# Two transformer-like layers on one core: the written-out order of all steps is given anew, and the filler matmuls of the head and the tail are left out

## The chip, the core and the metric

One core of a Trainium2 chip runs the whole program. The metric is the time of one execution on the device, in microseconds. Engines: TensorE (PE) multiplies matrices, VectorE (DVE), ScalarE (ACT) and GpSimd (POOL) work on elements, SyncE (SP) issues the DMAs. Each has its own queue of instructions and works in order; between engines there are semaphores.

## What is computed

Sixteen sequences of 256 tokens with 128 channels go through two layers. Of the reference only the frame is shown:

```python
x = L0_attn_hidden_states
xn = _layernorm(x)
x = x + _L0_attn_ref(xn, Wq, Wk, Wv, Wo) + _L0_ffn_ref(xn, W_fc, W_proj)
xn = _layernorm(x)
x = x + _L1_attn_ref(xn, ...) + _L1_ffn_ref(xn, w_freq_real, w_freq_imag, bias)
return x
```

`_L0_attn_ref` is causal attention with rotary embedding (16 heads of 64, 4 of keys and values), `_L0_ffn_ref` a squared-relu network whose output goes through five steps of a spiking neuron. `_L1_attn_ref` is a block with a scan over time (wkv), a gate, a second layernorm and a squared-relu network with a gate; `_L1_ffn_ref` is a product in the frequency domain, here one matrix.

## The kernel before

The 16 sequences are worked on in 8 chunks of 512 columns (two sequences each). The work of a chunk is cut into named steps, and each engine has a list of the steps in the order in which it issues them. The lists come from tables of places (LAGS, EACH_SEQUENCE, EACH_CHUNK, HEAD, TAIL, lines 69 to 140): each step has a number, its place in time counted in units of attention, and `steps_of` (line 188) sorts each engine's steps by it. So the tables set the order alone; what waits for what is set by semaphores in the code of each step, and no place can change a result.

A chunk has 24 units of attention (two sequences, two query tiles, two groups of keys, two lanes). Per unit u: `score` (PE, for two units at once, line 598), `top` (DVE, maximum), `exps` (ACT, exponentials and their sums), `rden` (DVE, reciprocal), `norm` (POOL, product), `turn` (PE, four transposes, L629), `copy` (ACT), `weigh` (PE, product with the values, L647) and `leave` (ACT). `score` of unit u waits for the exps of unit u-1, `turn` for norm and for the copy two units before.

Steps of layer 0, per sequence (/0, /1): `ln`, `lna`, `xnT` (layernorm and transpose), `rope0` to `rope4` (keys and queries: PE, DVE L1027 and L1028, POOL, then `weave` on SP, four DMAs each, line 505), `V`, `fc0`, `fc1`, `y`. Steps of a chunk: `lif`, `xadd`, `att0`, `att1`, `x1` close layer 0; then layer 1: `x1t`, `x1s`, `x1n`, `zhT`, `zT` (transpose, layernorm), `diff`, `mix` (L1051), `k`, `v`, `r`, `wkv0` to `wkv7` (the scan and its quotient, ending in rwkv), `x2` (PE, L729 and L731; the second matmul waits for rwkv), `x2t`, `x2s`, `x2n`, `gT` (second layernorm), `gmix`, `kk0` to `kk3`, `gr`, `kv0`, `kv1`, `fx`, `fin`. All that goes through PE and is not attention shares three banks (`w_bank`) in turn: a use waits for the reader of the use three before it (`open_bank`, line 544).

The work is a software pipeline over the chunks: while chunk c is in attention, chunk c-1 is in the first half of layer 1 and chunk c-2 in the second. There is a head (start), the chunks 0 and 1, a loop over the chunks 2 to 6 ("middle"), chunk 7 ("last") and a tail. In the tail most steps are cut into the two sequences, @0 and @1.

`warm0` to `warm7` are filler: `keep_warm` (line 560) issues as many products of the unit matrix with itself as WARM says, into a score bank that nobody reads. warm6 and warm7 stand in the head, the others in the tail. Each product shows as two instructions at L564.

Of the kernel before, what the change touches and what calls it, by code (L numbers as in the profile page):

```python
# [43 lines left out]
for b_ in range(NB):  # L44
    for t_ in range(2):
        for g_ in range(2):
# [30 lines left out]
    PE: {"xnT": 2.11, "rope0": 2.95, "rope1": 3.13, "rope2": 5.27, "V": 5.89, "rope3": 6.14, "fc0": 7.5,  # L77
          "rope4": 7.97, "fc1": 9.75, "y": 10.56},
    ACTS: {"lna": 0.89, "xnT": 1.54, "V": 5.25, "fc0": 6.95, "fc1": 8.57, "y": 11.13},
    DVE: {"ln": 0.16, "xnT": 2, "rope0": 3.61, "rope1": 4.59, "rope2": 5.95, "rope3": 6.97, "rope4": 8.17},  # L80
    POOL: {"ln": 0.14, "rope0": 3.96, "rope1": 4.59, "rope2": 7.16, "rope3": 7.17, "fc0": 7.17, "rope4": 8.22,
          "fc1": 9.75},
# [1195 lines left out]
```

## Time and profile before

| what | before |
|---|---|
| runs, us | 732.97, 730.88, 731.57; median 731.57 |
| profiled execution, us | 733.5 |
| its span, first to last instruction, us | 731.7 |
| mean granted TensorE clock, share of full | 0.981 |
| PE busy in the span | 677.4 us, 93% |
| ACT, DVE, POOL busy | 504.9 (69%), 497.3 (68%), 484.6 (66%) |

Times in the profile count from the start of the span. A busy PE is not PE at its peak: the ends of matmuls are modelled, and neighbours overlap. What ended an idle time is inferred from semaphores. In the rows by stretch a row has the stretch, its length, then the busy time of PE, PEld (weight loads), DVE, ACT and POOL with the number of instructions, the mean granted clock as a share of full, the busy share of the DMA engines and GB/s. In the timelines a row is a run of like instructions: start, length, engine, line, operation, output<-inputs, shapes, count.

### The profile page before, as it was taken

How to read it: one execution, taken by the hardware profiler on the slowest of the kernel's cores; microseconds unless marked ns; L12 is line 12 of the kernel's file. 1: busy time of each engine (PE TensorE's matmuls, PEld its weight loads, DVE VectorE, ACT ScalarE, POOL GpSimd, SP SyncE). 2: the span in 40 equal slices, each digit the busy share in tenths (PEclk: the TensorE clock that was granted, in tenths of full speed). 3: DMA queues.
4: the chain of work that ended last, by engine and by line, in shares of the span. 5: the costliest groups of instructions: out<-in, count | busy, mean ns of one | idle time of the engine just before them, and what ended most of it. 6: DMA issues, size and time to landing. Idle time of an engine off the chain costs nothing. (4 is left out here: it accounts for less than half of the span.)

```text
span 731.7 us, 15238 instructions
## 1 busy us (share of the span) xinstructions
PE 677.4 (93%) x4416; PEld 472.1 (65%) x4416; DVE 497.3 (68%) x1211; ACT 504.9 (69%) x1619; POOL 484.6 (66%) x476
## 2 busy tenths in 40 slices
...
DMA packets 35464, 31.51 MB, mean 43 GB/s; under 512 B 6112, under 2 KB 32480, under 8 KB 35424
## 3 DMA queue, kind: packets, MB, share of 16 engines
...
q8 instruction: 19, 0.31, 0.2%
...
## 5 line engine op out<-in xcount | busy, mean ns | idle before, releaser
L1171 POOL TENSOR_TENSOR probs<-probs,rden 128x512 f32<-128x512 f32 x192 | 205.6, 1080 | 110.0 <-DVE rden L1010 109.6
L793 ACT ACTIVATE probs<-s_bank,negmax 128x256 f32<-128x256 f32 (+1 forms) x512 | 207.7, 426 | 49.6 <-DVE negmax L953 49.6
L953 DVE TENSOR_REDUCE negmax<-s_bank 128x2 f32<-128x512 f32 (+1 forms) x192 | 123.4, 684 | 110.5 <-PE s_bank L617 110.5
L809 ACT ACTIVATE probsT<-t_bank 128x512 f32<-128x512 f32 x192 | 113.5, 617 | 40.1 <-PE t_bank L629 40.1
L612 PE MATMUL s_bank<-k_rot,q_rot 64*128 64x256 f32 (+1 forms) x1024 | 112.3, 350 | 10.2 <-ACT probs L793 6.3
L629 PE MATMUL t_bank<-ident,probs 128*128 128x128 f32 x768 | 114.4, 276 | 4.9 <-POOL probs L1171 4.8
L612 PEld LDWEIGHTS s_bank<-k_rot,q_rot 64*128 64x128 f32 x1024 | 77.6, 192 | 62.4 <-issue 44.1
L1178 POOL TENSOR_TENSOR direct<-direct,crossed 128x512 f32<-128x512 f32 x80 | 101.9, 1283 | 21.0 <-DVE crossed L1028 20.7
L629 PEld LDWEIGHTS t_bank<-ident,probs 128*128 128x128 f32 x768 | 90.4, 141 | 34.9 <-issue 16.7
L793 ACT ACTIVATION_READ_ACCUMULATOR probs<-s_bank,negmax 128x1 f32 x512 | 108.6, 212 | 0.0
L647 PE MATMUL o_bank<-probsT,v_sb 128*64 128x256 f32 (+1 forms) x640 | 104.6, 440 | 0.0
L1027 DVE TENSOR_TENSOR direct<-w_bank,rot 128x512 f32<-128x512 f32 x80 | 54.2, 678 | 22.8 <-PE w_bank L574 21.9
L1156 POOL TENSOR_TENSOR small<-small,m_half 128x2 f32<-128x2 f32 (+2 forms) x34 | 39.9, 1173 | 43.8 <-DVE small L940 43.1
L594 PE MATMUL w_bank<-o_T,wo 128*128 128x256 f32 x256 | 59.1, 380 | 0.1
L647 PEld LDWEIGHTS o_bank<-probsT,v_sb 128*64 128x64 f32 x640 | 37.7, 137 | 29.7 <-issue 14.7
L818 ACT ACTIVATE o_T<-o_bank 128x512 f32<-128x512 f32 x64 | 39.0, 610 | 22.9 <-PE o_bank L647 22.8
L1028 DVE TENSOR_TENSOR crossed<-w_bank,rot 128x512 f32<-128x512 f32 x80 | 54.3, 679 | 0.0
L594 PEld LDWEIGHTS w_bank<-o_T,wo 128*128 128x128 f32 x256 | 47.5, 190 | 6.7 <-issue 0.3
L1218 POOL TENSOR_TENSOR hid<-hid 128x512 f32<-128x512 f32 (+1 forms) x36 | 36.6, 1021 | 16.9 <-ACT hid L898 16.9
L617 PE MATMUL s_bank<-maskb,identb 128*128 128x256 bf16 (+1 forms) x192 | 45.4, 318 | 0.0
L572 PE MATMUL w_bank<-xnT,wq_upper 128*128 128x256 f32 x128 | 42.6, 333 | 0.0
L1010 DVE RECIPROCAL rden<-den 128x2 f32<-128x2 f32 (+1 forms) x192 | 28.1, 159 | 20.5 <-ACT probs L793 19.2
...
## 6 DMA issues: line engine op xcount, KB each, us to landing
q_rot<-direct SPq DMA_DIRECT2D x256, 64.0 KB, 2.0
...
```

Source lines behind the costliest of these rows:

```text
L594: ins = mm(w[:, cols], lhsT[:, f, :], rhs[:, f, cols], start=(f == 0), stop=(f == n - 1))
L612: mm(s_bank[(u + lane) % S_BUFS][:, i * nk:(i + 1) * nk], q, k_rot[rows, G, b * S:b * S + nk], start=(i == 0), stop=False, skip_group_chec ...
L617: mm(diag, identb[:], maskb[:].unsqueeze(1).broadcast_to([P, n, P]), start=False, stop=True, skip_group_check=True).then_inc(s_done, 1)
L629: ins = tr(t_bank[u % T_BUFS][:, dst * P:(dst + 1) * P], probs[:, u % P_BUFS, src * P:(src + 1) * P], W["ident"][:])
L647: ins = mm(o_bank[lane * D:lane * D + D, at * P:at * P + n], v_sb[:, b * 2 + kt, head:head + D], probsT[:, (u - 1 + lane) % PT_BUFS, kt * ...
L793: ins = act_fn(p[:, i, :], s[:, i, :], ACT.Exp, bias=negmax[:, u % S_BUFS, i:i + 1], accum_out=den[:, u % P_BUFS, i:i + 1])
L809: act_fn(probsT[:, u % PT_BUFS, :], t_bank[u % T_BUFS][:], ACT.Copy).then_inc(pt_done, 1)
L953: nc.vector.tensor_reduce(negmax[:, u % S_BUFS, 0:n], heads(s_bank[u % S_BUFS], n), AX_X, ALU.max, negate=True).then_inc(negmax_done, 1)
L1027: tt(direct[i % NR][:], w, W["rot"][:, 0, :].unsqueeze(1).broadcast_to([P, 2, S]), ALU.mult).then_inc(rope_prod, 1)
L1028: tt(crossed[i % 2][:, ::-1, :], w, W["rot"][:, 1:3, :], ALU.mult).then_inc(rope_prod, 1)
L1171: tt(p, p, rden[:, u % P_BUFS, 0:n].unsqueeze(2).broadcast_to([P, n, 512 // n]), ALU.mult).then_inc(normed_p, 1)
L1178: tt(direct[i % NR][:], direct[i % NR][:], crossed[i % 2][:], ALU.add).then_inc(rope_done, 2)
```

## The change

Every table of places gets new numbers, and the steps warm0 to warm7 have no place any more, so none is issued (WARM stays, unused). The code of the steps is the same. Extracts of the diff:

```diff
-    PE: {"weigh": (-2.92, 5.005, 4.93, 3.51), "score": (0.01, 0.01, 0.01, 0.01), "turn": (3.08, 2.33, 2.99, 2.91)},
-    ACTS: {"exps": (-0.05, -0.56, 0.14, -0.63), "copy": (3.02, 2.02, 2.59, 2.53), "leave": (14.28, 4.2, 10.83, 3.65)},
-    DVE: {"top": (-0, -1, 0.64, -0.33), "rden": (1.31, 1.15, 1.79, 0.83)},
-    POOL: {"norm": (0.43, 0.85, 1.53, 1.04)},
+    PE: {"weigh": (-3.31, 5.005, 5.005, 3.37), "score": (0.01, 0.01, 0.01, 0.01), "turn": (3.29, 2.54, 2.99, 2.72)},
+    ACTS: {"exps": (-0.11, -0.8, 0.1, -0.82), "copy": (2.47, 1.68, 2.27, 2.41), "leave": (12.28, 4.51, 8.54, 3.28)},
+    DVE: {"top": (-0.11, -1.06, 0.44, -0.55), "rden": (0.86, 0.82, 1.6, 0.84)},
+    POOL: {"norm": (0.55, 1.01, 1.34, 0.85)},
...
-    PE: {"att0/0": 24.32, "att1/0": 24.91, "att0/1": 30.07, "att1/1": 30.28, "x1t": 32.57, "zhT": 37.92,
-          "zT": 40.16, "k": 42.2, "v": 45.31, "r": 45.93, "my": 46.26, "x2": 52.15, "x2t": 53.26, "gT": 57.78,
-          "kk0": 59.82, "kk1": 60.37, "kk2": 61.93, "gr": 61.99, "kk3": 63.07, "kv0": 64.37, "kv1": 64.85},
-    ACTS: {"x1t": 31.99, "x1n": 35.59, "zhT": 37.5, "zT": 39.96, "v": 44.97, "wkv2": 45.97, "r": 47.27,
-          "x2": 51.35, "x2t": 51.59, "x2n": 54.26, "gT": 58, "kk0": 58.71, "kk1": 59.95, "kk2": 61.85, "gr": 61.85,
-          "kk3": 62.36},
...
+    PE: {"att0/0": 24.85, "att1/0": 24.98, "att0/1": 30.47, "att1/1": 31.35, "x1t": 32.26, "zhT": 36.54,
+          "zT": 40.15, "k": 42.81, "v": 45.75, "r": 45.81, "my": 46.17, "x2": 51.65, "x2t": 52.84, "gT": 57.48,
+          "kk0": 59.36, "kk1": 60.43, "kk2": 61.27, "gr": 61.95, "kk3": 62.7, "kv0": 64.75, "kv1": 65.06},
+    ACTS: {"x1t": 31.65, "x1n": 35.43, "zhT": 36.28, "zT": 40.05, "v": 45.36, "wkv2": 45.67, "r": 46.7,
+          "x2": 51.48, "x2t": 51.9, "x2n": 52.95, "gT": 58.09, "kk0": 59.26, "kk1": 59.72, "kk2": 61.46,
+          "gr": 61.47, "kk3": 62.24},
...
-    PE: {"xnT/0": -10.95, "rope0/0": -6.58, "rope1/0": -6.02, "V/0": -4.84, "rope2/0": -4.77, "rope3/0": -4.73,
-          "rope4/0": -3.45, "warm6": -0.54, "warm7": -0.31, "fc0/0": 0.37, "fc1/0": 1.83, "y/0": 6.22,
-          "dft0": 7.57, "dft1": 8.12, "dft2": 13.29},
...
-    DVE: {"ln/0": -18.39, "cut0": -13.85, "cut1": -9.98, "xnT/0": -9.72, "rope0/0": -8.1, "rope1/0": -7.39,
-          "rope2/0": -4.83, "rope3/0": -4.71, "rope4/0": -2.96, "cut2": -2.47, "cut3": -1.21},
...
-    SP: {"load0": -11.35, "load1": 2.73, "load3": 4.29, "load4": 13.47, "load2": 18},
...
+    PE: {"xnT/0": -9.72, "rope0/0": -9.1, "rope1/0": -5, "rope2/0": -4.04, "rope3/0": -3.05, "V/0": -3.04,
+          "rope4/0": -2.98, "fc0/0": 0.97, "fc1/0": 1.59, "y/0": 4.01, "dft0": 7.11, "dft1": 9.87, "dft2": 10.21},
...
+    DVE: {"ln/0": -18.5, "cut0": -13.45, "xnT/0": -12, "cut1": -10.24, "rope0/0": -6.16, "rope1/0": -3.77,
+          "rope2/0": -3.29, "rope3/0": -2.97, "cut2": -2.91, "rope4/0": -0.13, "cut3": -0.04},
...
+    SP: {"load0": -12.81, "load1": 2.79, "load3": 4.74, "load4": 11.54, "load2": 17.12},
...
-    PE: {"x1t@0": 2.96, "x2": 3.89, "x2t": 4.88, "x1t@1": 7.16, "gT": 8.84, "warm0": 9.5, "zT@0": 11.83,
-          "zhT@0": 14.02, "kk0": 14.76, "kk1": 15.72, "kk2": 17.47, "kk3": 19, "warm1": 19.36, "zT@1": 19.9,
-          "zhT@1": 19.95, "v@0": 19.95, "k@0": 22.47, "r@0": 23.48, "gr": 23.66, "kv0": 23.71, "kv1": 23.83,
-          "k@1": 23.88, "my@0": 24.57, "v@1": 24.59, "r@1": 25.2, "warm2": 25.69, "x2@0": 27.35, "my@1": 27.91,
-          "x2t@0": 29, "x2@1": 30.65, "warm3": 31.42, "x2t@1": 33.57, "gT@0": 34.52, "warm4": 34.59,
-          "kk0@0": 38.09, "gT@1": 39.92, "kk1@0": 40.05, "kk2@0": 40.94, "kk3@0": 41.16, "kk0@1": 41.82,
-          "kk1@1": 43.71, "gr@0": 44.32, "kv0@0": 45.39, "kv1@0": 46.09, "warm5": 46.42, "kk2@1": 46.56,
...
-    DVE: {"wkv6": 0.56, "wkv5": 1.27, "wkv7": 2.53, "x2s": 5.09, "x1s@0": 7.07, "x1s@1": 10.25, "gmix": 13.46,
-          "mix@0": 13.62, "wkv0@0": 13.64, "wkv1@0": 15.3, "wkv3@0": 21.76, "kv1": 23.59, "mix@1": 23.83,
-          "wkv0@1": 23.85, "wkv1@1": 24.58, "fin": 24.79, "wkv4@0": 25.91, "wkv6@0": 26.19, "wkv5@0": 26.95,
-          "my@0": 26.99, "wkv7@0": 27.22, "wkv3@1": 27.39, "wkv4@1": 27.79, "my@1": 28.41, "wkv5@1": 28.93,
-          "x2s@0": 29.44, "wkv6@1": 30.99, "wkv7@1": 32.47, "x2s@1": 33.95, "gmix@0": 36.67, "gmix@1": 45.67,
-          "kv1@0": 47.82, "fin@0": 48.85, "kv1@1": 50.04, "fin@1": 58.12},
...
+    PE: {"x1t@0": 4.27, "x2": 4.48, "x2t": 5.54, "gT": 9.01, "x1t@1": 9.42, "zhT@0": 15.16, "zT@0": 15.49,
+          "kk0": 15.54, "kk1": 17.31, "kk2": 17.49, "zhT@1": 19.59, "kk3": 20.05, "zT@1": 20.78, "k@0": 20.83,
+          "v@0": 21.93, "r@0": 23.12, "gr": 23.55, "kv0": 23.6, "kv1": 24.35, "k@1": 24.43, "my@0": 25.07,
+          "v@1": 25.26, "r@1": 25.52, "x2@0": 26.22, "x2t@0": 29.13, "my@1": 29.83, "x2@1": 31.79, "x2t@1": 35.08,
+          "gT@0": 35.64, "kk0@0": 36.58, "kk1@0": 37.37, "gT@1": 39.49, "kk2@0": 40.22, "kk3@0": 40.77,
+          "kk0@1": 41.23, "gr@0": 42.59, "kk1@1": 43.91, "kk2@1": 44.73, "kv0@0": 46.02, "kv1@0": 46.27,
...
+    DVE: {"wkv6": 0.71, "wkv5": 0.93, "wkv7": 2.52, "x1s@0": 4.07, "x2s": 4.43, "gmix": 9.08, "x1s@1": 11.5,
+          "mix@0": 13.9, "wkv0@0": 14.26, "wkv1@0": 19.57, "mix@1": 21.64, "wkv3@0": 21.94, "kv1": 24.57,
+          "wkv0@1": 24.83, "fin": 24.89, "wkv4@0": 25.14, "wkv5@0": 25.18, "wkv1@1": 26.84, "wkv6@0": 27.03,
+          "my@0": 27.2, "wkv7@0": 27.5, "wkv3@1": 27.7, "wkv4@1": 28.78, "wkv6@1": 29.23, "x2s@0": 30.14,
+          "my@1": 30.75, "wkv5@1": 32.13, "wkv7@1": 33.42, "x2s@1": 34.5, "gmix@0": 36.35, "gmix@1": 46.31,
...
-WARM = {"warm0": 24, "warm1": 2, "warm2": 13, "warm3": 15, "warm4": 2, "warm5": 1, "warm6": 11, "warm7": 15}
+WARM = {"warm0": 10, "warm1": 1, "warm2": 8, "warm3": 7, "warm4": 8, "warm5": 1, "warm6": 3, "warm7": 1}
```

Sorted, the places give these lists ([-1] and [-2] belong to chunks before the one in attention, [1] to the one after):

```text
middle, PE, before
score0 att0/0[-1] att1/0[-1] turn22[-1] turn23[-1] weigh21[-1] score2 xnT/1 weigh23[-1] rope0/1 turn0 rope1/1 turn1
score4 x2[-2] turn2 x2t[-2] rope2/1 turn3 V/1 weigh1 score6 att0/1[-1] rope3/1 att1/1[-1] turn4 fc0/1 turn5 rope4/1
weigh3 score8 x1t[-1] turn6 fc1/1 gT[-2] turn7 weigh5 score10 weigh7 y/1 turn8 kk0[-2] turn9 score12 kk1[-2] turn10
turn11 zhT[-1] weigh9 kk2[-2] gr[-2] score14 xnT/0[1] weigh11 rope0/0[1] kk3[-2] turn12 rope1/0[1] turn13 score16
zT[-1] kv0[-2] kv1[-2] turn14 rope2/0[1] turn15 V/0[1] weigh13 score18 rope3/0[1] k[-1] turn16 fc0/0[1] turn17
rope4/0[1] weigh15 score20 turn18 v[-1] fc1/0[1] turn19 weigh17 r[-1] score22 my[-1] weigh19 y/0[1] turn20 turn21
middle, PE, after
score0 att0/0[-1] att1/0[-1] turn22[-1] turn23[-1] weigh21[-1] score2 xnT/1 weigh23[-1] rope0/1 rope1/1 turn0 turn1
x2[-2] score4 x2t[-2] rope2/1 turn2 V/1 turn3 weigh1 score6 att0/1[-1] rope3/1 turn4 att1/1[-1] fc0/1 turn5 rope4/1
weigh3 score8 x1t[-1] turn6 gT[-2] fc1/1 turn7 weigh5 score10 weigh7 turn8 y/1 kk0[-2] turn9 score12 kk1[-2] zhT[-1]
turn10 kk2[-2] turn11 gr[-2] weigh9 score14 xnT/0[1] weigh11 kk3[-2] rope0/0[1] rope1/0[1] turn12 turn13 score16
zT[-1] kv0[-2] rope2/0[1] kv1[-2] turn14 V/0[1] turn15 weigh13 score18 rope3/0[1] k[-1] turn16 fc0/0[1] turn17
rope4/0[1] weigh15 score20 turn18 fc1/0[1] turn19 v[-1] r[-1] weigh17 score22 my[-1] weigh19 turn20 y/0[1] turn21
middle, ACT, before
exps1 copy22[-1] lna/1 copy23[-1] xnT/1 exps2 exps3 leave23[-1] copy0 copy1 x2[-2] x2t[-2] exps4 exps5 copy2 copy3
leave1 V/1 exps6 x2n[-2] exps7 copy4 fc0/1 leave3 copy5 x1t[-1] exps8 exps9 fc1/1 copy6 copy7 gT[-2] exps10 exps11
copy8 leave7 kk0[-2] y/1 copy9 x1n[-1] exps12 kk1[-2] exps13 copy10 lna/0[1] zhT[-1] copy11 xnT/0[1] kk2[-2] gr[-2]
exps14 kk3[-2] exps15 leave11 copy12 copy13 zT[-1] exps16 exps17 copy14 copy15 leave13 V/0[1] exps18 exps19 copy16
fc0/0[1] leave15 copy17 exps20 exps21 fc1/0[1] copy18 v[-1] copy19 wkv2[-1] exps22 exps23 copy20 leave19 y/0[1] r[-1]
copy21 exps0[1]
middle, ACT, after
exps1 copy22[-1] lna/1 copy23[-1] xnT/1 exps2 exps3 leave23[-1] copy0 copy1 x2[-2] x2t[-2] exps4 exps5 copy2 copy3
x2n[-2] leave1 V/1 exps6 exps7 copy4 fc0/1 copy5 leave3 x1t[-1] exps8 exps9 copy6 fc1/1 copy7 gT[-2] exps10 exps11
copy8 leave7 y/1 kk0[-2] copy9 x1n[-1] kk1[-2] exps12 exps13 copy10 zhT[-1] lna/0[1] copy11 kk2[-2] gr[-2] xnT/0[1]
exps14 exps15 kk3[-2] leave11 copy12 copy13 zT[-1] exps16 exps17 copy14 copy15 leave13 V/0[1] exps18 exps19 copy16
fc0/0[1] copy17 leave15 exps20 exps21 copy18 fc1/0[1] v[-1] copy19 wkv2[-1] exps22 exps23 copy20 leave19 y/0[1] r[-1]
copy21 exps0[1]
tail, PE, before
att0/0[-1] att1/0[-1] turn22[-1] turn23[-1] weigh21[-1] weigh23[-1] x1t@0[-1] x2[-2] x2t[-2] att0/1[-1] att1/1[-1]
x1t@1 gT[-2] warm0[-1] zT@0[-1] zhT@0[-1] kk0[-2] kk1[-2] kk2[-2] kk3[-2] warm1[-1] zT@1 zhT@1 v@0[-1] k@0[-1] r@0[-1]
gr[-2] kv0[-2] kv1[-2] k@1 my@0[-1] v@1 r@1 warm2[-1] x2@0[-1] my@1 x2t@0[-1] x2@1 warm3[-1] x2t@1 gT@0[-1] warm4[-1]
kk0@0[-1] gT@1 kk1@0[-1] kk2@0[-1] kk3@0[-1] kk0@1 kk1@1 gr@0[-1] kv0@0[-1] kv1@0[-1] warm5[-1] kk2@1 gr@1 kk3@1 kv0@1
kv1@1
tail, PE, after
att0/0[-1] att1/0[-1] turn22[-1] turn23[-1] weigh21[-1] weigh23[-1] x1t@0[-1] x2[-2] x2t[-2] att0/1[-1] att1/1[-1]
gT[-2] x1t@1 zhT@0[-1] zT@0[-1] kk0[-2] kk1[-2] kk2[-2] zhT@1 kk3[-2] zT@1 k@0[-1] v@0[-1] r@0[-1] gr[-2] kv0[-2]
kv1[-2] k@1 my@0[-1] v@1 r@1 x2@0[-1] x2t@0[-1] my@1 x2@1 x2t@1 gT@0[-1] kk0@0[-1] kk1@0[-1] gT@1 kk2@0[-1] kk3@0[-1]
kk0@1 gr@0[-1] kk1@1 kk2@1 kv0@0[-1] kv1@0[-1] kk3@1 gr@1 kv0@1 kv1@1
```

On DVE in the loop rden0 goes behind x1/0 and wkv6, rden1 ahead of top2, rden13 ahead of top14, lif1 ahead of kv1, xadd ahead of rden17, x1/1 behind rden7, fin behind rden21; top0 and top1 go from the loop's start to its end. On POOL wkv4 goes ahead of norm0, rope0/1 ahead of norm3, x2s ahead of norm4, norm4 ahead of rope1/1, rope2/1 ahead of fx, norm12 ahead of kk1, kk3 ahead of norm14, norm16 ahead of rope1/0, norm18, fc0/0 and norm19 ahead of rope3/0; norm23 goes from the start to the end. In the head DVE does xnT/0 ahead of cut1, cut2 ahead of rope4/0 and cut3 (the split of wfc) behind top0 and top1; PE does V/0 behind rope3/0; SP issues load1 and load3 behind the weaves of rope0/1 and rope1/1, load4 ahead of the next ln/0 and load2 ahead of rope2/0. In the tail POOL does x1s@0 ahead of x2s, and fx@0 ahead of wkv4@1; DVE does gmix ahead of x1s@1, x1s@0 ahead of x2s and kv1@1 ahead of fin@0.

## Rows read from the trace of the kernel before

**Rows 1.** Busy time by stretch: two chunks, a middle pass and a part, last chunk, tail and a part.
```profile
22.66:94.27 71.61, 63.12 (x453) 47.10 (x453) 38.34 (x94) 47.75 (x175) 44.93 (x44) 0.90 0.31 84
94.27:169.56 75.29, 71.64 (x497) 51.70 (x497) 49.60 (x123) 55.95 (x188) 46.54 (x45) 0.95 0.16 43
333.31:415.19 81.88, 80.21 (x527) 54.65 (x527) 60.53 (x146) 62.47 (x201) 60.25 (x57) 1.00 0.16 42
372.03:386.76 14.73, 14.01 (x94) 8.12 (x93) 9.04 (x25) 14.50 (x48) 10.90 (x12) 1.00 0.00 0
578.93:650.60 71.67, 69.20 (x449) 45.42 (x448) 48.49 (x119) 55.37 (x185) 47.67 (x46) 1.00 0.08 20
650.60:731.70 81.10, 59.25 (x303) 42.03 (x300) 44.59 (x116) 30.38 (x69) 36.69 (x46) 0.95 0.03 10
717.20:720.60 3.40, 3.11 (x9) 2.29 (x9) 1.09 (x2) 1.84 (x5) 2.05 (x4) 0.50 0.00 0
```

**Rows 2.** PE's timeline in one middle pass; in brackets idle time before, and releaser.
```profile
348.13 1.02 PE L731 MATMUL w_bank<-rwkv,a_wo 128*128 128x512 f32 x2
348.99 0.60 PE L629 MATMUL t_bank<-ident,probs 128*128 128x128 f32 x4
349.99 0.65 PE L557 MATMUL w_bank<-ident,x_sb 128*128 128x128 f32 x4 [0.40 <-ACT x_sb L886]
...
376.77 0.66 PE L629 MATMUL t_bank<-ident,probs 128*128 128x128 f32 x4 [0.34 <-POOL probs L1171]
...
380.87 1.16 PE L612 MATMUL s_bank<-k_rot,q_rot 64*128 64x128 f32 x16
...
382.87 0.41 PE L557 MATMUL w_bank<-ident,x_tok 128*128 128x128 f32 x2 [0.31 <-ACT h_pad L868]
...
388.20 1.13 PE L612 MATMUL s_bank<-k_rot,q_rot 64*128 64x256 f32 x8 [0.26 <-ACT probs L793]
```

**Rows 3.** ACT's timeline in the same pass.
```profile
372.03 0.60 ACT L809 ACTIVATE probsT<-t_bank 128x512 f32<-128x512 f32 x1 [0.83 <-PE t_bank L629]
...
380.58 0.23 ACT L793 ACTIVATION_READ_ACCUMULATOR probs<-s_bank,negmax 128x1 f32 x1
...
381.92 0.81 ACT L868 ACTIVATE h_pad<-w_bank,vecs 128x512 f32<-128x512 f32 x1
...
386.16 0.60 ACT L898 ACTIVATE hid<-w_bank 128x512 f32<-128x512 f32 x1
```

**Rows 4.** DVE's timeline in the same pass.
```profile
384.16 3.62 DVE L1051 SCALAR_TENSOR_TENSOR mixed<-diff,vecs,h_pad 128x512 f32<-128x512 f32 x3
...
388.36 0.67 DVE L1028 TENSOR_TENSOR crossed<-w_bank,rot 128x512 f32<-128x512 f32 x1
```

**Rows 5.** PE's timeline in the second chunk.
```profile
137.80 2.08 PE L612 MATMUL s_bank<-k_rot,q_rot 64*128 64x128 f32 x16 [2.87 <-ACT probs L793]
```

**Rows 6.** Timelines of PE, then DVE, in the head.
```profile
15.64 5.97 PE L564 MATMUL s_bank<-ident 128*128 128x128 f32 x52
...
28.25 2.08 PE L612 MATMUL s_bank<-k_rot,q_rot 64*128 64x128 f32 x16 [2.47 <-DMA q_rot<-direct]
...
33.67 0.69 PE L557 MATMUL w_bank<-ident,x_tok 128*128 128x128 f32 x2 [2.37 <-ACT x_tok L782]
...
18.71 1.51 DVE L982 CAST wfc_upper<-o_T 128x512 fp32r<-128x512 f32 x1
```

**Rows 7.** Timelines of PE, then ACT, in the tail.
```profile
673.22 5.52 PE L564 MATMUL s_bank<-ident 128*128 128x128 f32 x48
...
707.31 1.22 PE L731 MATMUL w_bank<-rwkv,a_wo 128*128 128x256 f32 x2 [4.22 <-DVE rwkv L1109]
708.32 4.49 PE L564 MATMUL s_bank<-ident 128*128 128x128 f32 x30
712.65 0.38 PE L557 MATMUL w_bank<-ident,x_sb 128*128 128x128 f32 x2
...
726.59 1.99 PE L594 MATMUL w_bank<-hid,f_wv 128*128 128x256 f32 x8 [1.16 <-POOL hid L1218]
...
708.56 0.38 ACT L886 ACTIVATE x_sb<-w_bank 128x256 f32<-128x256 f32 x1 [5.49 <-PE w_bank L731]
```

More of the change, by code:

```diff
@@ L76 @@
 EACH_SEQUENCE = {
[L77 to L82, printed above, removed]
```

34 lines of the change are left out of this document (20 added, 14 removed), and 23 rows, old and new, of the table TAIL.

## The prediction

> **What bounds the kernel now.** Read the stretches first [rows 1]: one pass of the middle loop takes 81.88 us and TensorE (PE) is busy for 80.21 of it at full clock, while DVE, ACT and POOL are near 60. Five such passes are more than half of the span, so there only PE's own waits can be won. The first two chunks (71.61 and 75.29) and the tail (81.10) are looser: PE is busy 63.12, 71.64 and 59.25, and the mean granted clock is 0.90, 0.95 and 0.95.
>
> Next, PE's timeline inside one pass [rows 2]. It shows where PE stands. Back-to-back steps overlap in these rows by some 0.16 (the L731 row ends at 349.15, the next starts at 348.99), so an idle of 0.40 means 0.56 lost. Four places stand out: x2t waits 0.40 for ACT's copy of x2, turn11 0.34 for POOL's norm, xnT/0 0.31 for ACT, score16 0.26 for ACT's exps15. Together 1.31, with the overlaps 1.95 of 81.88.
>
> Then ACT from 372.03 to 386.76: it is busy 14.50 of 14.73 [rows 1], and the last two waits of PE are its ends (exps13 ends at 380.81 and score14 starts at 380.87; h_pad ends at 382.73, xnT/0 starts at 382.87 [rows 2, 3]). For some 15 us of each pass ACT's queue is the bound, not PE.
>
> Last, the tail [rows 7]. There the work is a chain over all engines, and the filler matmuls lie on it: x2@1 ends on PE at 708.53, ACT has copied it at 708.94, but its transposes x2t@1 start at 712.65, because 30 filler instructions (warm3) run from 708.32 to 712.81.
>
> **The change part by part.** The profiled execution took 733.5, 1.9 over the median of the runs (731.57); I sum against 733.5 and take the 1.9 off at the end.
>
> *Middle loop.* (a) x2 goes ahead of score4, and turn2 behind x2t and rope2/1. Between x2 and x2t there is now a whole score step (eight matmuls like the 1.13 row, then the mask) instead of four transposes of 0.60 [rows 2]. ACT's copy fits under it: minus 0.56. x2 needs rwkv only for its second matmul, so starting it earlier finds rwkv there. Score4 starts later in the order, but exps4 stood in ACT's queue behind the x2t copy anyway, and that copy comes earlier. (b) turn8 goes ahead of y/1. ACT stood 0.83 for turn8 [rows 3]; copy8 can now start at once. Behind it y/1 and kk0 still have to come from PE, so I take 0.46 of the 0.83 for x1n and all that follows on ACT. (c) zhT and kk2 go between turn9 and turn11, under norm10 and norm11: turn11's wait goes, but score14 behind it waits for exps13, so this is worth nothing beyond (b). (d) kk3's relu (0.60 [rows 3]) goes behind exps15, so exps15 and score16 come 0.5 earlier (the rows overlap by 0.1). Against it, xnT/0's copy goes behind kk2's and gr's; kk3 on PE now fills that time, and rope0/0 behind kk3 finds xnT_rest just there. (e) The banks rotate by three. kv0 used to take the bank of kk3, now that of rope0/0, whose reader on DVE stands behind mix (3.62) and ended at 389.03 [rows 4]. With score16 some 1.5 earlier than 388.20 and 1.8 of score16 and zT behind it, kv0 would be ready at 388.5 and waits until about 389.0: plus 0.45 (ends 0 and 1.0: mix shorter, or rope0/0 later). Behind kv0 on PE stand rope2/0, kv1, turn14 and score18; POOL and ACT have their inputs by then.
>
> Sum of a pass: -0.56 - 0.46 - 0.5 + 0.45 = -1.07, taken as **-1.1**; five passes -5.5. Ends: nothing, if ACT takes it all back, and 1.95, if all four waits go.
>
> The other moves in the loop have slack. On POOL, x2s goes ahead of norm4 and fx behind rope2/1; norm0 goes behind wkv4, norm4 ahead of rope1/1, norm16 ahead of rope1/0, norm7 ahead of rope3/1. A norm that waits holds up the rope additions behind it, and with them SyncE's weaves (4 DMAs each), by 2 to 4 us; PE needs the woven tiles only at the next half, tens of us later. On ACT, x2n now waits for POOL's x2s with leave1, V/1 and exps6 queued behind it; x2s comes earlier too, and PE asks for exps7 only at score8, behind att0/1, rope3/1, att1/1, fc0/1, rope4/1 and weigh3. DVE's swaps (rden0, x1/0, wkv6; kv1, lif1; fin, rden20) and the tops and norm23 that cross the loop's edge keep their neighbours within 2 us. I cost all of these at zero; the cover is the slack of DVE, POOL and SP, and without it each would cost its own operation (0.2 to 3.6) once a pass.
>
> *Last chunk* (578.93): the same swaps without the next chunk's ropes: **-1.0**, ends 0 and -1.9.
>
> *Second chunk.* The same ACT queue stops score14 for longer: idle 2.87, and its 16 matmuls then take 2.08 instead of 1.16, because the granted clock has fallen to 1.2 GHz [rows 2, 5]. (b) brings exps13 0.8 earlier here, and zhT's wait moves ahead of the turns, which parts the idle time. The clock may then hold; what it cost lies between the 0.92 on this one row and 3.8 (75.29 us at 0.95 instead of 1). I take 0.8 and a quarter of the middle of these, 2.4: **-1.4**, ends 0 and -4.
>
> *Head.* warm6 and warm7 (52 instructions, 15.64 to 21.61) end before score0, which waits for a DMA, so taking them away frees nothing on the path [rows 6]. The clock may fall earlier. cut3, the split of wfc (from 18.71; 1.51 for its first part alone), goes behind top0 and top1, which wait for score0: fc0/0 now waits for it, and score2 stands behind fc0/0 and fc1/0 on PE. Score2 waited for a DMA until 28.25 anyway; I expect it at 30. xnT/1 followed only at 33.67, behind an idle time of 2.37 that ACT's layernorm ended, so the delay is covered. SyncE issues load1 and load3 behind the weaves of rope0/1 and rope1/1, and load2 later; their users come after 45 us. Sum **0**, ends -2 (the clock rises earlier because PE then works without a pause) and +1.
>
> *Tail.* 57 filler matmuls go. warm0 (673.22 to 678.74 [rows 7]) held zT@0 and zhT@0, but diff@0 on POOL is now queued behind x1s@1, so little comes of it. warm3 is the term: x2t@1 starts right after ACT's 708.94 instead of at 712.65, minus 3.7. Its rwkv@1 comes some 0.4 earlier, because kv0 and kv1 run sooner. What it costs: fin@0 and its store now stand behind kv1@1, plus 0.1 to 0.6. And the clock: x2t@1, gT@0, kk0@0 and kk1@0 at 1.2 GHz instead of 2.4 (row 707.31 took 1.22 at the low one); the clock stood at 0.50 there before too, from 717.20 to 720.60 [rows 1]. Sum **-4.0**, ends +1.4 (below) and -6.
>
> Total: -5.5 - 1.0 - 1.4 + 0 - 4.0 = -11.9; 733.5 - 11.9 - 1.9 = **719.7**.
>
> Here the Trainium skill speaks against the change. Its page "TensorE: Matmul & The Clock Gate", section "Why this matters for your kernels", advises to leave no idle gaps between bursts of matmuls, or the clock drops to half. The trace agrees [rows 5], though in the tail the clock had fallen even with the fillers (the 1.22 at 707.31 [rows 7]). By that rule the time would be the first rival's below, 725.0; by the rows alone it is 719.7.
>
> **The rivals.**
> - *The tail stays at 1.2 GHz to its end.* For it: PE idled 4.22 ahead of the row at 707.31, and without warm3 only short steps follow it. Price: the eight kv matmuls of each half take 1.99 at 2.4 GHz [rows 7], so 2.0 more twice, and three steps of kk and gr some 0.4 each: 5.3. Against it: before, PE was busy 3.11 of the 3.40 us from 717.20 at the low clock [rows 1], and the kv matmuls behind that ran at the high one [rows 7]; from kk0@0 on the new order has hardly a pause either. Time 719.7 + 5.3 = 725.0.
> - *ACT takes the loop's gain back*: copy8 earlier only meets a later y/1 and x1n, and score14 and xnT/0 wait as long as PE came early. Six passes give 0 instead of 6.5: 726.2. For it: ACT has hardly a pause there [rows 1].
> - *Both*: 731.5, no difference that a measurement of this kernel can tell (about 0.3%, 2.2 us).
> - *Slower: the clock falls in every pass.* Place: score14 and xnT/0, where all the waits of the pass now gather. Price: as in the second chunk, between 0.9 and 3.8 a pass, 2.4 in the middle; six passes 14.4, so 734.1, slower from 2.4 on. It decides from a wait near the 2.87 of [rows 5]; I expect 0.65 and 0.5 there, so it is unlikely.
> - *More than forecast*: all four waits go, six times 0.85 more: 714.6 (0.85 is 1.95 less the 1.1).
>
> **How the numbers follow.** Forecast 0.50, low clock in the tail 0.15, ACT's queue 0.15, more 0.05, both 0.07, slower 0.08. Faster: 0.50 + 0.15 + 0.15 + 0.05 = 0.85; same 0.07; slower 0.08. The range 713 to 728 takes in the ends of the head (-2, +1) and the tail (-6) around the forecast and the first two rivals; it leaves out the last cases, 0.15 in all.
>
> **What would show it.** Score0 to score0 in the middle at 80.8 instead of 81.88; x2t without idle time; score14 still behind exps13 by about 0.65; kv0 waiting for DVE's L1028; score14 of the second chunk some 0.8 earlier; x2t@1 within 0.2 of ACT's x2 copy; and the matmuls behind it at 1.2 GHz until PE has worked for a while. A pass of 81.9 or more, or a clock at 0.5 from 700 to the end, would make it wrong.

## The result and the profile after

The changed kernel takes 710.32 us (median of 4 runs, 709.34 to 715.06) against 732.27 (median of 4): ratio 0.9714, 95% interval 0.9668 to 0.9761. The forecast was 719.7 with a range of 713 to 728. The direction was right; the gain was 22 where 12 was forecast, and the time lies below the range.

First the stretches, each from the first matmul of a chunk (score0) to that of the next. Behind the loop this differs from the cut in [rows 1]: there the last chunk ended at 650.60, inside the work that still belongs to it; the first step of the tail starts at 654.14. So these rows of the kernel before, same columns, replace two of [rows 1], and a third is needed below:

```profile
33.67:41.40 7.73, 6.74 (x30) 5.71 (x30) 3.35 (x8) 4.80 (x20) 6.97 (x8) 0.50 0.00 1
...
578.93:654.14 75.21, 72.64 (x470) 47.22 (x469) 50.63 (x123) 58.91 (x193) 50.51 (x48) 1.00 0.08 22
654.14:731.70 77.56, 55.81 (x280) 40.23 (x280) 42.45 (x113) 26.84 (x61) 33.85 (x43) 0.95 0.02 8
```

The changed kernel: two chunks, a middle pass, last chunk, tail, and the two stretches of the tail at half clock:

```profile
22.38:89.94 67.56, 62.51 (x453) 46.69 (x453) 38.72 (x96) 48.74 (x177) 44.80 (x44) 0.92 0.30 82
89.94:161.55 71.61, 68.58 (x497) 49.79 (x496) 48.15 (x123) 56.04 (x189) 45.54 (x45) 1.00 0.20 52
321.16:400.96 79.80, 78.64 (x527) 54.40 (x527) 60.25 (x146) 62.23 (x201) 59.53 (x57) 1.00 0.16 43
560.56:633.56 73.00, 71.12 (x469) 47.34 (x469) 52.30 (x124) 57.44 (x189) 50.62 (x48) 1.00 0.08 23
633.56:708.70 75.14, 48.08 (x168) 27.82 (x166) 42.56 (x113) 27.38 (x63) 33.43 (x44) 0.82 0.02 8
654.50:661.50 7.00, 5.59 (x9) 2.16 (x9) 4.32 (x14) 2.74 (x7) 4.12 (x6) 0.51 0.00 0
675.00:696.00 21.00, 10.91 (x26) 6.07 (x26) 11.69 (x36) 6.18 (x14) 9.84 (x16) 0.51 0.00 0
```

| stretch | before | after | measured | forecast |
|---|---|---|---|---|
| head, to the first score0 | 22.66 | 22.38 | -0.3 | 0 with the next |
| first chunk | 71.61 | 67.56 | -4.0 | 0 |
| second chunk | 75.29 | 71.61 | -3.7 | -1.4 |
| five passes of the loop | 5 x 81.88 | 5 x 79.80 | -10.4 | -5.5 |
| last chunk | 75.21 | 73.00 | -2.2 | -1.0 |
| tail | 77.56 | 75.14 | -2.4 | -4.0 |
| span | 731.7 | 708.7 | -23.0 | -11.9 |

PE's timeline of the changed kernel, at the places of [rows 2, 5, 6, 7]:

```profile
22.38 2.08 PE L610 MATMUL s_bank<-k_rot,q_rot 64*128 64x128 f32 x16 [6.76 <-DMA q_rot<-direct]
...
27.44 0.58 PE L570 MATMUL w_bank<-xnT,wfc_upper 128*128 128x256 f32 x1 [2.01 <-DVE wfc_rest L982]
...
132.63 1.16 PE L610 MATMUL s_bank<-k_rot,q_rot 64*128 64x128 f32 x16 [2.00 <-ACT probs L791]
...
336.83 0.60 PE L555 MATMUL w_bank<-ident,x_sb 128*128 128x128 f32 x4
...
364.52 0.60 PE L627 MATMUL t_bank<-ident,probs 128*128 128x128 f32 x4
...
367.67 1.16 PE L610 MATMUL s_bank<-k_rot,q_rot 64*128 64x128 f32 x16 [0.63 <-ACT probs L791]
...
369.58 0.44 PE L555 MATMUL w_bank<-ident,x_tok 128*128 128x128 f32 x2 [0.22 <-ACT x_tok L780]
...
374.43 1.13 PE L610 MATMUL s_bank<-k_rot,q_rot 64*128 64x256 f32 x8
...
376.16 1.88 PE L592 MATMUL w_bank<-hid,f_wv 128*128 128x512 f32 x4
...
655.96 5.49 PE L566 MATMUL w_bank<-gmixed,f_wk 128*128 128x512 f32 x6 [1.41 <-DVE gmixed L1115]
...
687.48 1.22 PE L729 MATMUL w_bank<-rwkv,a_wo 128*128 128x256 f32 x2 [2.78 <-DVE rwkv L1107]
...
689.17 0.69 PE L555 MATMUL w_bank<-ident,x_sb 128*128 128x128 f32 x2 [0.47 <-ACT x_sb L884]
```

ACT's x2 copy ahead of the last of these rows:

```profile
688.73 0.38 ACT L884 ACTIVATE x_sb<-w_bank 128x256 f32<-128x256 f32 x1 [5.32 <-PE w_bank L729]
```

In the loop x2t (336.83), turn11 (364.52) and score16 (374.43) stand without idle time, and so does kv0 (376.16), where the forecast had put a new wait. Score14 waits 0.63 (0.65 was forecast) and xnT/0 still 0.22. In the head fc0/0 waits 2.01 for cut3. In the tail kk0 to kk2 take 5.49 at half clock, and x2t@1 waits 0.47 for ACT's x2 copy and starts 0.06 behind its end (689.11), within the 0.2 of the forecast.

### The profile page after: what moved, and what is told of

Read it like the earlier page. It is cut to its first block and busy times, and to the rows that moved or that the text cites. A ratio compares the mean times of both kernels' runs of the same rounds, so it can differ in the third digit from the quotient of the medians.

```text
span 708.7 us, 14916 instructions
## 1 busy us (share of the span) xinstructions
PE 651.2 (92%) x4250; PEld 450.3 (64%) x4250; DVE 494.9 (70%) x1211; ACT 503.8 (71%) x1619; POOL 479.6 (68%) x476
## 5 line engine op out<-in xcount | busy, mean ns | idle before, releaser
L807 ACT ACTIVATE probsT<-t_bank 128x512 f32<-128x512 f32 x192 | 115.4, 626 | 18.3 <-PE t_bank L627 18.3
L791 ACT ACTIVATION_READ_ACCUMULATOR probs<-s_bank,negmax 128x1 f32 x512 | 114.1, 223 | 0.0
L627 PE MATMUL t_bank<-ident,probs 128*128 128x128 f32 x768 | 111.6, 274 | 2.0 <-POOL probs L1169 2.0
L627 PEld LDWEIGHTS t_bank<-ident,probs 128*128 128x128 f32 x768 | 88.9, 140 | 24.7 <-issue 19.2
L1216 POOL TENSOR_TENSOR hid<-hid 128x512 f32<-128x512 f32 (+1 forms) x36 | 34.3, 959 | 20.0 <-ACT hid L896 19.3
```

The lines of the kernel that those rows point to most:

```text
L627: ins = tr(t_bank[u % T_BUFS][:, dst * P:(dst + 1) * P], probs[:, u % P_BUFS, src * P:(src + 1) * P], W["ident"][:])
L791: ins = act_fn(p[:, i, :], s[:, i, :], ACT.Exp, bias=negmax[:, u % S_BUFS, i:i + 1], accum_out=den[:, u % P_BUFS, i:i + 1])
L807: act_fn(probsT[:, u % PT_BUFS, :], t_bank[u % T_BUFS][:], ACT.Copy).then_inc(pt_done, 1)
```

## The experiments

All stretches from one profiled execution of each kernel, us; the median is that of the timed runs (one run where no interval is given below).

| kernel | head | first | second | pass | last | tail | median |
|---|---|---|---|---|---|---|---|
| before | 22.66 | 71.60 | 75.29 | 81.88 | 75.21 | 77.56 | 732.27 |
| changed | 22.38 | 67.56 | 71.62 | 79.80 | 73.00 | 75.14 | 710.32 |
| e1_before_no_filler | 22.76 | 69.62 | 74.27 | 81.87 | 74.94 | 74.74 | 727.73 |
| e2_after_filler | 22.46 | 71.08 | 72.68 | 79.83 | 73.57 | 83.76 | 723.29 |
| e3_head_of_before | 23.20 | 69.64 | 72.77 | 79.80 | 73.19 | 75.00 | 713.69 |
| e4_ends_only | 22.40 | 70.38 | 74.72 | 81.87 | 74.94 | 74.98 | 729.29 |
| h1_old_head_no_filler | 24.54 | 68.33 | 71.54 | 79.79 | 73.02 | 75.10 | 714.08 |
| s1_x2_first | 22.97 | 72.29 | 75.31 | 81.26 | 74.71 | 77.74 | 731.09 |
| s2_turn8_first | 23.11 | 72.13 | 74.40 | 81.42 | 74.95 | 78.43 | 731.88 |
| s3_kk3_later | 22.78 | 71.33 | 74.25 | 81.88 | 74.98 | 78.79 | 733.32 |
| s4_all_three | 22.71 | 69.91 | 73.13 | 80.79 | 74.26 | 77.84 | 723.62 |
| p1_three_and_pool | 23.07 | 70.77 | 74.38 | 80.25 | 73.43 | 78.02 | 722.70 |
| p2_pool_undone | 22.68 | 67.24 | 72.75 | 80.60 | 74.02 | 75.44 | 716.93 |
| m1_mix_reader_late | 22.56 | 68.50 | 73.25 | 81.63 | 73.33 | 74.91 | 722.52 |
| n1_neighbours | 23.36 | 69.95 | 74.02 | 81.69 | 74.93 | 78.41 | 730.96 |
| t1_tail_order | 22.77 | 67.21 | 72.74 | 79.80 | 72.98 | 74.11 | 709.18 |
| t2_tail_filler | 22.47 | 67.20 | 72.93 | 79.78 | 72.98 | 74.50 | 710.52 |
| t3_tail_both | 22.50 | 67.43 | 72.69 | 79.80 | 73.00 | 72.17 | 709.07 |

Within one kernel the five passes agree to 0.13, in all but one of them to 0.07, so one profiled execution measures the loop well. Head and first two chunks do not repeat so well; there only differences near 1 us are read.

**Fillers, head and loop apart (e1 to e4, h1).**

e1, the kernel before:

```diff
-          "rope4/0": -3.45, "warm6": -0.54, "warm7": -0.31, "fc0/0": 0.37, "fc1/0": 1.83, "y/0": 6.22,
+          "rope4/0": -3.45, "fc0/0": 0.37, "fc1/0": 1.83, "y/0": 6.22,
...
```

> The kernel before with warm0 to warm7 left out, every other place as it was. Filler theory: in the head the fillers only put off the fall of the clock, so that the 14 us at half clock come where PE has work; without them these 14 us begin some 8 us earlier (near 19.5 instead of 27.5) and the first chunk falls from 71.61 by 2 to 4. In the tail x2t@1 starts 3.7 earlier and the low clock gives 1 to 2 of it back, so 77.56 falls by 2 to 3. Second chunk 75.29 and passes 81.88 as before; in all about 5 to 6 less than before. Order theory: the first chunk's 4 us come from its new order of steps, and it stays within 0.5 of 71.61; only the tail falls, 2 to 3 less in all.

Ratio 0.994 (0.992 to 0.9961). First chunk -2.0, tail -2.8, passes unchanged: both within the filler theory's bounds. The half clock came in two parts, though, from 21.1 to 27.9 and from 34.7 to 38.1, and not as one stretch of 14 us.

e2, the changed kernel:

```diff
+          "rope4/0": -2.98, "warm6": -0.54, "warm7": -0.31, "fc0/0": 0.97, "fc1/0": 1.59, "y/0": 4.01,
...
+WARM = {"warm0": 24, "warm1": 2, "warm2": 13, "warm3": 15, "warm4": 2, "warm5": 1, "warm6": 11, "warm7": 15}
```

> The changed kernel with the fillers of before put back (their counts, between the same steps as far as these stand together). Filler theory: the first chunk goes from 67.56 up by 2 to 4, its low clock back to 27 to 41; the tail up by 2 to 3 from 75.14, with warm3 again between x2@1 and x2t@1. Second chunk 71.61 and passes 79.80 as in the changed kernel; about 5 to 6 more than the changed kernel. Order theory: the first chunk stays within 0.5 of 67.56; tail plus 2 to 3.

Ratio 0.9869 (0.9836 to 0.9901). First chunk +3.5 as expected, but the tail +8.6, far over the 2 to 3: counted from the tail's start, kk0 comes 5.1 later behind warm0, x2@1 3.9 later, and x2t@1 another 3.6 behind warm3.

e3 puts the table HEAD and WARM of before into the changed kernel; h1 is e3 without warm6 and warm7; e4 puts LAGS, EACH_SEQUENCE and EACH_CHUNK of before into it. The edits are those of the diff, the other way round.

> The changed kernel with the whole table HEAD of before (with warm6 and warm7); the loop and the tail stay as changed. Head theory: the first chunk goes back to 71 to 72, as all of its 4 us belong to the head's table and fillers. Loop theory: half or more of the 4 us is the loop's order at work in the first chunk, and it stays at 69.5 or below. For the second chunk: 71.61 if its gain is the loop's order alone, 74 or more if it hangs on what the head leaves to it. Passes 79.80, tail 75.14.

> The loop's tables (LAGS, EACH_SEQUENCE, EACH_CHUNK) of before with HEAD and TAIL as changed and no filler. Independent stages: first chunk 67.6 to 68.5, second chunk 75.29, passes 81.88, last chunk 75.2, tail near 75.1, in all some 6 to 7 less than before. If the second chunk's half clock hangs on the head and not on the loop's order, it falls to 72 or below here.

> The changed kernel with the head's order of before, but without warm6 and warm7. Additive theory: leaving the fillers out gave 1.98 in the old head (69.62 against 71.60), so the first chunk falls from 69.64 (old head, fillers) to about 67.7, no better than the changed head's 67.56. If the new head's order costs what it cost with the old loop (70.38 against 69.62), it falls to 66.8 and the kernel is 0.8 faster than the changed one. Rest of the kernel as changed: second chunk 71.6 (72.8 if the clock falls there as with the old head and its fillers), passes 79.80, tail 75.1.

Ratios: e3 0.9736 (0.9715 to 0.9758), e4 0.9954 (0.994 to 0.9969), h1 0.974 (0.9719 to 0.976). The first chunk's 4 us belong to neither theory alone. With the same head and fillers the loop's order takes 2.0, 1.3 and 2.8 off it (before to e3, e1 to h1, e4 to changed); the fillers' absence takes 2.0, 1.3 and 3.5 off (before to e1, e3 to h1, e2 to changed). e4 fell short of its 67.6 to 68.5 (70.38), and h1 (714.08) is no gain over the changed kernel (710.32).

What the fillers did is read from the clock. The half clock lasted from 27.7 to 41.4 before and from 19.7 to 33.4 after: 13.7 us both times. Up to the second sequence's xnT/1 (33.67 before, 33.14 after) PE stands idle in either kernel, before for a transfer (2.47) and ACT's layernorm (2.37), after for a transfer (6.76 ahead of score0) and cut3 (2.01). Behind xnT/1 PE was busy 6.74 us at half clock before (the row 33.67:41.40 above), which at full clock is half as much: 3.4 lost. After, only 0.2 us of the half clock lies behind xnT/1. In e1, h1 and e4 the clock fell a second time, for 3.4 us behind xnT/1; this row is e4:

```profile
34.50:38.00 3.50, 3.28 (x15) 3.28 (x16) 1.80 (x6) 3.04 (x15) 3.18 (x5) 0.51 0.03 7
```

That is some 1.6 lost, and a part of why e4 fell short. So of the 2.8 between e4 and the changed kernel only some 1.2 are the loop's order, near the 1.3 between e1 and h1, which both had such a fall. The loop order's part is plain in one place. PE's timeline of the kernel before has turn18 of the first chunk waiting for norm18 on POOL:

```profile
86.32 0.66 PE L629 MATMUL t_bank<-ident,probs 128*128 128x128 f32 x4 [1.03 <-POOL probs L1171]
```

The same wait stands in e1 and e4 (1.01 and 1.04), which have the old loop, and is gone in e3 and in the changed kernel, where norm18 goes ahead of the rope addition on POOL. In the head's new order DVE reads rope0/0 between 10.50 and 10.88 in all eight profiles that have it, in the old between 10.76 and 12.65 in ten: there cut1, which waits for a weight's transfer (2.05 in h1), stands ahead of xnT/0. That is h1's late head.

**Single moves in the loop (s1 to s4).** Edits of the kernel before, s1, then s2, then s3; s4 has all:

```diff
+... "my": 46.26, "x2": 51.65, "x2t": 52.84, "gT": 57.78,
...
+          "rope4": 7.97, "fc1": 9.75, "y": 11.2},
+    ACTS: {"lna": 0.89, "xnT": 1.54, "V": 5.25, "fc0": 6.95, "fc1": 8.57, "y": 10.68},
...
+          "kk3": 62.45},
```

> The kernel before with x2 put ahead of score4 and x2t ahead of turn2 on PE, nothing else. Forecast's step (a): x2t no longer waits, the pass falls from 81.88 by 0.56 to 0.65, to 81.25 to 81.3. Rival (ACT takes it back): score14 stands still behind exps13 and waits that much longer, pass 81.8 or more.

> The kernel before with turn8 ahead of y/1 on PE and y/1's copy ahead of kk0's on ACT, nothing else. Forecast's step (b): ACT's copy8, x1n and exps13 come 0.4 earlier, score14 too, and the pass falls by 0.4 to 0.5 to about 81.45. Rival: turn11 still waits for norm11 and the gain is below 0.1. In the second chunk score14 comes some 0.4 earlier; if that is enough for the clock to hold, the chunk falls by 2 to 3 from 75.29, else by 0.4.

> The kernel before with kk3's relu behind exps15 on ACT, nothing else. Forecast's step (d): exps15 and score16 come 0.5 earlier; PE's wait at score16 was only 0.26 (0.4 with the overlap), so alone it gives 0.3 to 0.4 a pass, and kv0 behind it then may wait for the bank of rope0/0's reader by up to 0.4: pass between 81.5 and 81.9.

> The kernel before with the three moves at once. If they add up as the forecast has it without its kv0 term: 0.6 + 0.45 + 0.5, pass 80.3. If kv0's wait takes 0.45 of it: 80.8. The banks don't rotate here as in the changed kernel (kv0 still has the bank of kk3), so the difference to 79.80 is what the other moves are worth, 0.5.

Measured per pass: -0.62, -0.46, 0.00, and -1.09 together. The first two are the forecast's (a) and (b) to within 0.06; s2's edit also puts turn20 ahead of y/0, and 0.04 of its 0.46 come from there. The third is worth nothing alone: score16's wait went (0.33), and the same 0.33 came back two steps later, ahead of kv0. PE's timeline of s3:

```profile
388.82 3.70 PE L594 MATMUL w_bank<-hid,f_wv 128*128 128x512 f32 x8 [0.27 <-POOL hid L1218]
```

The releaser is POOL's square of kk3 (L1218). The bank of the forecast's step (e) is not in play here, as kv0 still takes the bank of kk3 in this order.

**POOL's queue and kv0's bank (p1, p2, m1).** p1 is s4 with "kk3" on POOL at 62.41; p2 is the changed kernel with it at 62.56; m1 is the changed kernel with "lif1" on DVE at 15. The edit of p2:

```diff
-          "kk0": 58.95, "kk1": 60.87, "kk2": 61.2, "kk3": 62.51},
+          "kk0": 58.95, "kk1": 60.87, "kk2": 61.2, "kk3": 62.56},
```

> s4 (three moves in the kernel before) and on POOL kk3's square ahead of norm14, as in the changed kernel. In s4 kv0 waited for that square (0.27 of idle time), which stood behind norm14, which waits for rden14 behind mix on DVE. Theory that this queue is what (d) ran into: kv0 comes 0.43 earlier and the pass falls from 80.79 to 80.35. Rival (the bank of the forecast's step (e), or nothing of the kind): pass stays at 80.7 to 80.8.

> The changed kernel with this one swap undone: on POOL kk3's square behind norm14 again. Same theory: norm14 waits for rden14 until 374.6 in the trace of the changed kernel, the square ends at 376.65, kv0 starts 0.5 later than now, and the pass goes from 79.80 to 80.2 to 80.3. Rival: no wait, 79.80.

> The changed kernel with lif1 (2.03 on DVE) put ahead of DVE's reading of rope0/0's bank, so that this bank comes free 2.0 later, at 377.8 instead of 375.75 in the trace's time. Bank theory (the forecast's step (e): kv0 has that bank and now has 0.4 to spare): kv0 starts at 377.8 instead of 376.16, the pass grows by 1.3 to 1.6 to 81.1 to 81.4. Rival: kv0 does not hang on this bank, or later slack takes it up; pass below 80.2.

p1: 80.25, so this one swap on POOL is worth 0.54 a pass, where the forecast had costed it at zero. Undone in the changed kernel (p2) it costs 0.80, more than expected. PE, then POOL in p2:

```profile
379.52 1.98 PE L592 MATMUL w_bank<-hid,f_wv 128*128 128x512 f32 x4 [0.51 <-POOL hid L1216]
```

```profile
377.35 1.04 POOL L1169 TENSOR_TENSOR probs<-probs,rden 128x512 f32<-128x512 f32 x1 [2.04 <-DVE rden L1008]
378.35 1.04 POOL L1216 TENSOR_TENSOR hid<-hid 128x512 f32<-128x512 f32 x1
```

norm14 waits 2.04 for rden14, which stands behind mix on DVE; the square behind it ends at 379.39, and kv0 starts at 379.52.

m1: 81.63, +1.83, even over the expected 1.3 to 1.6. PE, then DVE in m1:

```profile
384.28 1.98 PE L592 MATMUL w_bank<-hid,f_wv 128*128 128x512 f32 x4 [1.54 <-DVE crossed L1026]
```

```profile
383.55 0.68 DVE L1026 TENSOR_TENSOR crossed<-w_bank,rot 128x512 f32<-128x512 f32 x1
```

The bank wait of (e) is real: kv0 starts 0.05 after rope0/0's reader ends. In the changed kernel it does not show, because that reader ends at 375.75, 0.4 ahead of kv0. DVE of the changed kernel (the first row is the second chunk's mix), then POOL beside it, then POOL beside the mix of [rows 4] in the kernel before:

```profile
135.74 2.06 DVE L1049 SCALAR_TENSOR_TENSOR mixed<-diff,vecs,h_pad 128x512 f32<-128x512 f32 x3
...
371.64 2.85 DVE L1049 SCALAR_TENSOR_TENSOR mixed<-diff,vecs,h_pad 128x512 f32<-128x512 f32 x3
...
375.08 0.67 DVE L1026 TENSOR_TENSOR crossed<-w_bank,rot 128x512 f32<-128x512 f32 x1
```

```profile
371.57 1.04 POOL L1169 TENSOR_TENSOR probs<-probs,rden 128x512 f32<-128x512 f32 x1
374.62 1.04 POOL L1216 TENSOR_TENSOR hid<-hid 128x512 f32<-128x512 f32 x1 [2.00 <-ACT hid L896]
```

```profile
384.27 1.51 POOL L1218 TENSOR_TENSOR hid<-hid 128x512 f32<-128x512 f32 x1 [0.42 <-ACT hid L898]
385.74 1.49 POOL L1171 TENSOR_TENSOR probs<-probs,rden 128x512 f32<-128x512 f32 x1
```

The same three operations of mix take 2.06 with POOL idle, 2.85 beside one product on POOL and 3.62 beside two, and the two then took 1.5 instead of 1.04. The Trainium skill, page "SBUF — State Buffer", section "SBUF: two separate sides", says that DVE and GpSimd lock a shared pair of ports against each other where DVE reads two SBUF inputs and GpSimd reads SBUF, and that the loser waits for the whole instruction. The trace agrees, instruction by instruction. In the pass before, the two engines took turns: mix's first operation 0.72, POOL's square 1.51, mix's second 1.53, POOL's product 1.49, mix's third 1.53, each of the long ones waiting for the other engine's. In the changed kernel POOL's product began 0.06 ahead of mix and kept its 1.04; mix's first operation took 1.53 and the other two 0.74 each. In the new order POOL's square of kk2 is done just before mix starts (371.62 against 371.64).

**Neighbours (n1).** The kernel before with `"v": 45.92, "r": 45.925` on PE.

> The kernel before with only this changed on PE: fc1/0 ahead of v, and v and r behind turn19, ahead of weigh17 (as in the changed kernel). No wait stands there in either trace. Neighbour theory (what PE loses between two steps depends on which two kinds meet): the pass falls by 0.15 to 0.2, to 81.7. Rival: order without a wait is worth nothing, 81.87.

81.69, -0.19: an order without any wait is worth something. All of it lies between turn18 and my. From start to start turn18 took 0.44 ahead of v and 0.36 ahead of fc1/0.

**The tail (t1 to t3).** Edits of the changed kernel; t3 has both:

```diff
-"kv1": 24.35, "k@1": 24.43, "my@0": 25.07, "v@1": 25.26, "r@1": 25.52,
+"k@1": 24.1, "v@1": 24.2, "kv1": 24.35, "r@1": 24.5, "my@0": 25.07,
...
-"wkv2@1": 26.13,
+"wkv2@1": 25.95,
...
-"wkv0@1": 24.83, "wkv1@1": 26.84,
+"wkv0@1": 24, "wkv1@1": 24.3,
...
-"wkv4@0": 27.16,
+"wkv4@0": 25,
```

```diff
+"warm0": 8.9, "gT": 9.01,
+"zhT@0": 15.16, "warm1": 15.3, "zT@0": 15.49, "warm2": 15.52,
+WARM = {"warm0": 7, "warm1": 2, "warm2": 5, ...
```

> The changed kernel with another order in the tail: k@1 and v@1 ahead of kv1, r@1 behind it, wkv0@1 and wkv1@1 on DVE ahead of kv1 and fin, exps of wkv2@1 ahead of r@1 on ACT, wkv4@0 ahead of wkv2@1 on POOL. Theory: the tail's length is set by the second half's chain through wkv2@1 on POOL, which now starts at 43.2 of the tail because its inputs queue behind the old chunk's steps; it starts up to 4 earlier, and the tail falls from 75.14 by 2 to 4. Rival (the half clock sets the tail): PE is then idle in other places, the half clock only moves, and the tail stays within 1 of 75.14.

> The changed kernel with 14 filler products put only where PE stood idle ahead of kk0 in the tail: 7 ahead of gT (2.0 idle), 2 ahead of zT@0 (0.5) and 5 ahead of kk0 (1.4); no others. Theory of what the forecast missed in the tail: without warm0 the clock falls at 654.5, kk0, kk1 and kk2 take 1.86, 1.71 and 1.71 instead of 0.93 at full clock, and all behind them comes 0.9 later. With the clock held the tail falls by 0.5 to 1.2 from 75.14. Rival: what follows kk3 waits for other engines anyway, and the tail stays within 0.3.

> Both of the last two. If they act on different stretches: tail lower than 75.14 by the sum, 2.5 to 5.

Ratios 0.9683 (0.9658 to 0.9707), 0.9703 (0.9687 to 0.9719), 0.9704 (0.9676 to 0.9731): none can be told from the changed kernel's 0.9714 by its time. By the profiles, one execution each, the tail falls by 1.0, 0.6 and 3.0: t1 short of its 2 to 4, t2 within its bounds, t3 more than the sum of the two. In t2 the same six matmuls run at full clock:

```profile
656.92 2.84 PE L566 MATMUL w_bank<-gmixed,f_wk 128*128 128x512 f32 x6 [0.29 <-DVE gmixed L1115]
```

2.84 instead of 5.49, and 0.6 of the 2.65 reaches rwkv@1 and the end. In t1 rwkv@1 comes 2.4 earlier, but the half clock then lasts to 700.0, some 3.3 later in the tail than in the changed kernel, and 1.4 is lost again. In t3 rwkv@1 comes 3.0 earlier, the half clock ends 3.1 earlier in the tail than in the changed kernel, and all of the 3.0 reaches the end. All three had the second chunk at 72.7 to 72.9, 1.1 to 1.3 over the changed kernel's 71.62 (next section).

## Why the prediction was wrong

The span fell by 23.0 where the sum had 11.9. Of the 11.1 between them the loop has 4.9, head and first chunk 4.3, the second chunk 2.3, the last 1.2; the tail missed by 1.6 the other way and so hid a part of it.

*Middle loop: right places, wrong sum.* (a) and (b) measured 0.62 and 0.46 (s1, s2). (d) failed as a step of its own: behind score16 stood POOL's square of kk3, and the swap that frees it was left among the "other moves in the loop", all costed at zero. With it (d) gives 0.54 (p1), near the 0.5 forecast. The failing term is (e), +0.45, which measured 0: kv0 does hang on that bank (m1), but mix, which the forecast took at its 3.62, came 0.36 earlier in the pass and took 2.85, and the bank was free 0.4 before kv0. The forecast had named this end ("mix shorter"), yet it put the wait into the sum. Neighbours gave 0.19 (n1). 0.62 + 0.46 + 0.54 + 0.19 = 1.81 of the 2.08. The other 0.27 stay unassigned: 0.24 of them lie ahead of score16, which starts 53.27 into the pass against 53.51 in p1. Five passes: -10.4 instead of -5.5. In the last chunk too the swap on POOL counted: 0.83 between s4 and p1.

*First chunk: mis-sized at 0, with an end of -2.* The forecast asked only whether the fillers' own time lay on the path. What counted was where the half clock falls: the fillers put it off into work that waits for nothing (e1, e2). It also put nothing for the loop's new order inside this chunk, which the runs give 1.2 to 2.0. The feared delay by cut3 is there (2.01 at 27.44) and covered, as forecast, but with nothing to spare: the idle time of 2.37 ahead of xnT/1 is gone.

*Second chunk: both terms too small.* Score14 came 0.84 earlier in the chunk, as forecast (0.8), its wait fell by 0.87, and the clock held in the profiled execution. s2, with (b) and the same fall of the clock as before, shows what this alone is worth: 0.89. Two comparisons price the clock. With the new loop order the chunk took 71.5 to 71.6 where the clock held (changed, h1) and 72.7 to 72.9 where it fell for 3.4 us (e2, e3, p2, t1 to t3): 1.1 to 1.4. With the old one it took 75.3 with a fall of 6.8 us (before, s1) and 74.0 to 74.7 with one of 3.4 (n1, s3, e1, e4): 0.6 to 1.3. That makes 1.7 to 2.7 of the 3.7, where the forecast took 0.6; the rest, 1.0 to 2.0, is the order, where it took 0.8. But score14's wait alone doesn't decide the fall, as the forecast had it (from a wait near 2.87): with the same 2.00 ahead of it the clock fell in e2, e3, p2 and t1 to t3 and held in the changed kernel, h1 and m1; with 2.81 it held in s4. This row is e3:

```profile
136.50:140.50 4.00, 4.00 (x20) 1.79 (x18) 3.23 (x6) 3.71 (x18) 2.04 (x2) 0.57 0.01 4
```

t1 to t3 have the changed kernel's order in every step up to the tail, so the order alone does not decide it either. So some 1.1 of this chunk's time may come and go without any change to the loop; what decides it was not settled.

*Tail: -4.0 forecast, -2.4 measured.* warm3's term was right: x2t@1 starts 3.7 sooner behind x2@1. The step "rwkv@1 comes some 0.4 earlier" failed: x2@1, which waits for it, came 0.75 later, counted from the tail's start. The step "little comes of warm0" had looked only at what waits for it: without it kk0 to kk2 ran at half clock, and with the clock held there (t2) 0.62 of the 0.75 come back. e1, in the old order and without any filler, is 0.93 later, so the new order is not needed for the delay. That leaves 2.9 of gain at x2t@1 and 2.4 at the end. The other 0.5 went where the half clock lasted to 695.6; the forecast had named this cost but put no figure for it into the sum. Whether the clock alone took the 0.5 is not shown.

*Rivals.* Low clock to the end: no, it rose at 695.6 (the terms of its price add up to 5.2, not 5.3). ACT takes the gain back: no. Clock falls in every pass: no, 1.00 in the pass. "More than forecast" was the true case, at 0.05, and priced at 714.6; it had the loop alone in it. Its 1.95 a pass lies near the measured 2.08, but partly by luck: xnT/0 kept 0.22 of its wait, and the missing bank wait and the neighbours were not in it. The Trainium skill (page "TensorE: Matmul & The Clock Gate", section "Why this matters for your kernels") advises to leave no idle gaps between bursts of matmuls, or the clock drops. The trace agrees that the tail fell to half clock (0.51 from 675 to 696), and the change paid off all the same: 710.32, where the forecast had put 725.0 beside this rule.
